# A two-layer graph network on one core: three column bands for the entries, W1 inside the stream, two bands of layer 2 gathered while the matrix streams

**Trace summary.** One profiled execution on the slowest core, in us unless ns is written; L12 is line 12 of the kernel. 1 busy time (PEld: TensorE's weight loads), 2 busy tenths in 40 slices (PEclk: granted clock), 3 DMA queues, 4 the chain that ended last, 5 costly groups with the idle time before them and its releaser, 6 DMA issues.

```text
span 1408.3 us, 21855 instructions
## 1 busy us (share of the span) xinstructions
PE 1058.5 (75%) x5297; PEld 692.5 (49%) x5297; DVE 1084.3 (77%) x5980; ACT 864.2 (61%) x1268; POOL 688.8 (49%) x918
## 2 busy tenths in 40 slices
PE   3788888877788878877878778878777857656565
PEld 1345455445454545544545545545444546555554
DVE  3578788878888878878878878887887666777775
ACT  6677677777767767768767767777775412222221
POOL 1344444444434444535443544444444348888884
PEclk9577778888878878879888889787987676787876
DMA  9999999999999999999999999999998013333332
GB/s 377 389 410 409 353 408 411 350 412 408 375 397 410 357 396 409 397 378 410 408 344 410 409 359 410 409 381 410 407 410 284 19 29 85 96 95 94 93 97 60
DMA packets 131897, 449.47 MB, mean 319 GB/s; under 512 B 35866, under 2 KB 86296, under 8 KB 91765
## 3 DMA queue, kind: packets, MB, share of 16 engines
q1 hardware_dynamic: 77108, 410.50, 73.0%
q0 software_dynamic: 20864, 22.14, 6.4%
q10 hardware_dynamic: 33792, 15.38, 3.8%
HBM read 442.92 MB, written 10.24 MB: 322 GB/s over the span
## 4 chain that ended last, share of the span: by engine, by line
DMA 45%; SPq 13%; POOL 12%; PE 12%; issue 11%; ACT 4%; DVE 2%; ACTq 0%; POOLq 0%; DVEq 0%
DMA adj_rows<-in_adj_dram 43%; POOL G L475 9%; SPq L341 8%; SPq L316 4%; ACT signs L688 4%; PE bank L522 3%; PE bank L557 3%; PE bank L560 3%; DMA feat<-in_x_dram 2%; PE bank L546 1%; POOL Gs L471 1%; POOL vix L469 1%; PE bank L596 1%; DMA G<-y_scratch,jix 1%; PE bank L551 0%
## 5 line engine op out<-in xcount | busy, mean ns | idle before, releaser
L688 ACT ACTIVATE signs<-adj_rows 128x2500 bf16<-128x2500 f32 (+1 forms) x316 | 720.9, 2281 | 144.1 <-DMA adj_rows<-in_adj_dram 141.1
L522 PE MATMUL bank<-signs,pow 128*128 128x500 bf16 (+1 forms) x1580 | 466.0, 434 | 217.6 <-ACT signs L688 215.7
L522 PEld LDWEIGHTS bank<-signs,pow 128*128 128x128 bf16 (+1 forms) x1580 | 144.3, 107 | 454.3 <-ACT signs L688 211.9
L448 POOL DMA_INDIRECT G<-in_L_gnn_item_feat_dram,jix x237 | 238.2, 1005 | 72.2 <-issue 72.2
L444 POOL DMA_INDIRECT vraw<-in_adj_dram,vix x237 | 225.8, 953 | 74.2 <-issue 74.1
L438 POOL TENSOR_TENSOR vix<-rel,tile_base 128x3 uint32<-128x3 uint32 x79 | 14.7, 186 | 492.6 <-DVE rel L946 460.1
L596 PE MATMUL bank<-M,G 128*128 128x128 f32 x474 | 116.1, 370 | 92.8 <-DMA G<-y_scratch,jix 53.2
L475 POOL DMA_INDIRECT G<-y_scratch,jix x158 | 152.9, 968 | 40.0 <-issue 31.0
L596 PEld LDWEIGHTS bank<-M,G 128*128 128x128 f32 x474 | 93.2, 265 | 107.6 <-issue 57.9
L557 PE MATMUL bank<-M,G 128*128 128x128 f32 x632 | 118.6, 351 | 0.0
L717 ACT COPY aggT<-bank 128x128 f32<-128x128 f32 x79 | 20.9, 265 | 154.7 <-PE bank L560 154.7
(11 more groups left out here) (145 smaller groups left out, 1922.5 us busy)
## 6 DMA issues: line engine op xcount, KB each, us to landing
adj_rows<-in_adj_dram SPq DMA_DIRECT2D x312, 1250.0 KB, 24.0
G<-in_L_gnn_item_feat_dram ACTq DMA_DIRECT2D x78, 64.0 KB, 7.8
y_scratch<-y ACTq DMA_DIRECT2D x78, 64.0 KB
G<-y_scratch SPq DMA_DIRECT2D x78, 64.0 KB
out_dram<-y ACTq DMA_DIRECT2D x78, 64.0 KB
feat<-in_x_dram SPq DMA_DIRECT2D x9, 512.0 KB, 25.7
vraw<-in_adj_dram,vix POOLq DMA_INDIRECT x237, 5.9
G<-in_L_gnn_item_feat_dram,jix POOLq DMA_INDIRECT x237, 6.0
```

Of the source, the lines that this page charges most:

```text
L448: pool.indirect_dma_start(G[pp][:, q, :], None, item, bass.IndirectOffsetOnAxis(ap=jix[pp][:, q:q + 1], axis=0), bounds_check=N - 1, oob_i ...
L522: last = nc.tensor.matmul(psM[pp][:, 0:CW], pow2[0:n, blk, :], signs[p][0:n, j * CW:(j + 1) * CW], start=(blk == 0), stop=(blk == NB - 1))
L688: nc.scalar.activation(signs[p][0:n, :], adj_rows[b][0:n, p * PW:(p + 1) * PW], ACT.Sign, accum_out=sgn[b][0:n, p:p + 1]).then_inc(s_sign[ ...
```

**Timings so far.**

- time, median of 3 runs: 1409.75 us (1409.29 to 1410.82)
- the profiled execution: 1409.86 us, span 1408.3 us
- PE / DVE / ACT / POOL busy over the span: 75% / 77% / 61% / 49%
- DMA busy share, slices 1 to 30 of 40: 0.8 to 0.9 and more
- DMA busy share, slices 31 to 40 of 40: 0.0 to 0.3
- POOL busy share, the last 7 slices: 0.8
- all DMA traffic: 449.47 MB

**Computes.**

```python
h = item @ W_item.T + b_item
x1 = layernorm(x + relu(adj @ h + x @ W_user.T + b_user))
d = adj.sum(axis=1) ** -0.5
A = d[:, None] * adj * d[None, :]
out = layernorm(x1 + relu(A @ x1 @ W1))
```

**Patch.** The entries of a tile go to three chunks by column: columns 6656 and up (band 0), 3328 to 6655 (band 1) and 0 to 3327 (band 2), so that a chunk of band 2 needs only the y of the first 26 tiles, and one of band 1 the first 52. Each x1 tile is multiplied with W1 in the stream, so y = d * x1 @ W1 is what is stored and gathered. From iteration 33 on, up to three y chunks an iteration (four once the loads are over) are gathered, multiplied and added to `zacc` in the same loop as the stream: by the schedule below 143 of the 237 chunks, 111 of them while tiles are still loaded. A final loop gathers the other 94, adds them on TensorE and normalizes in groups of four tiles. The matrix pieces have a ring of 7 (8 before) and the signs one of 3 (4 before); loops and waits are written out per tile. Layer 1's aggregation swaps its operands: the row sums come as a 129th column, and VectorE adds the diagonal's share where TensorE had a fourth matmul. The index list has -1 where there is no entry, and the gather skips such rows. The last rows of `x` are loaded with their group, before the last tiles. The fallback keeps its work and shares memory with the stream.

Cut to its core (removed functions stand above):

```diff
-GROUP = 4
 NB = 20
 PIECES = 4
 SLOTS = 16
 CH = 3
-RING = 4
-LAG = 7
-LAG2 = 7
+RING = 3
+ADJ_RING = 7
+SIGN_RING = 3
+EARLY = 3
+LATE = 4
+GRING = 8
+MRING = 4
+XT = 8
+OB = 4
 EXP_MASK = 0x7F800000
 LOW = -1.0e9
...
+    BT = (NT // 3, 2 * (NT // 3), NT)
+    THR = (BT[1] * P, BT[0] * P, 0)
+    LAST_TILE = (NT - 1, BT[1] - 1, BT[0] - 1)
...
+    early = []
+    listed_chunks = set()
+    for i in range(ITERS - 1):
+        room = EARLY if i < NT else LATE
+        now = []
+        for q in (2, 1):
+            for t in range(NT):
+                if len(now) < room and (t, q) not in listed_chunks and t <= i - 8 and LAST_TILE[q] <= i - 8:
+                    now.append((t, q))
+                    listed_chunks.add((t, q))
+        early.append(now)
...
+    rest_of = []
+    for t in range(NT):
+        rest = [(t, q) for q in (2, 1, 0) if (t, q) not in listed_chunks]
+        for c in rest:
+            chunk_of[c] = len(order)
+            order.append(c)
+        rest_of.append(rest)
...
+            def load(t):
+                n = height(t)
                 for p in range(PIECES):
+                    k = PIECES * t + p
+                    if k >= ADJ_RING:
+                        j = k - ADJ_RING
...
+            def load_group(g):
+                t0, t1 = g * XT, min((g + 1) * XT, NFULL)
+                sp.dma_start(diag[:, t0:t1], diag_view[:, t0:t1],
+                             allow_slow_non_contiguous=True).then_inc(s_diag[g % 2], 16)
+                sp.dma_start(xall[:, t0:t1, :],
+                             x[t0 * P:t1 * P, :].rearrange("(b p) d -> p b d", p=P)).then_inc(s_x[g % 2], 16)
+                if g == XG - 1:
+                    sp.dma_start(diag[0:REST, NFULL:NT], tail_view,
+                                 allow_slow_non_contiguous=True).then_inc(s_diag[g % 2], 16)
+                    sp.dma_start(xall[0:REST, NFULL, :], x[NFULL * P:N, :]).then_inc(s_x[g % 2], 16)
...
+            def gather_y(c):
+                t, q = order[c]
+                known = min((LAST_TILE[q] + 1) * P, N)
+                pool.wait_ge(s_L2, max(c - (GRING - 1), 0))
+                pool.indirect_dma_start(G2[c % GRING][:, :], None, y_dram[0:known, :],
+                                        bass.IndirectOffsetOnAxis(ap=jall[:, t * CH + q:t * CH + q + 1], axis=0),
+                                        bounds_check=known - 1, oob_is_err=False).then_inc(s_G2[c % GRING], 16)
...
+            for i in range(ITERS):
+                for t, q in early[i]:
+                    if LAST_TILE[q] > seen:
+                        seen = LAST_TILE[q]
+                        wait_stored(seen)
+                    gather_y(chunk_of[t, q])
+                t = i - 2
                 if live(t):
...
+            wait_stored(NT - 1)
+            for c in range(NEARLY, NT * CH):
...
+            def aggregate(t):
+                r = t % RING
+                pe.wait_ge(s_M, t + 1)
+                pe.wait_ge(s_G[r], 16 * CH * (t // RING + 1))
+                pe.wait_ge(s_aggv, t)
+                for q in range(CH):
+                    last = nc.tensor.matmul(psG, M[t % 2][:, q, :], G[r][:, q, :],
+                                            start=(q == 0), stop=(q == CH - 1))
+                last.then_inc(s_agg, 1)
...
+            def multiply_W1(t):
+                pe.wait_ge(s_x1c, t + 1)
+                pe.wait_ge(s_y, t)
+                nc.tensor.matmul(psW, x1T[:, :], W1sb[:, :], start=True, stop=True).then_inc(s_W1, 1)
+            def sum_chunk(c, n):
+                pe.wait_ge(s_M2, c + 1)
+                pe.wait_ge(s_G2[c % GRING], 16 * (c // GRING + 1))
+                pe.wait_ge(s_acc, c - n)
+                nc.tensor.matmul(psL[n], M2[c % MRING][:, :], G2[c % GRING][:, :],
+                                 start=True, stop=True).then_inc(s_L2, 1)
...
+            for t in range(NT):
+                pe.wait_ge(s_acc, NEARLY)
+                if t in bare:
+                    pe.wait_ge(s_scaled, bare.index(t) + 1)
+                pe.wait_ge(s_mread, NT)
+                pe.wait_ge(s_y, NT)
+                pe.wait_ge(s_u, max(t - (len(psL2) - 1), 0))
+                nc.tensor.matmul(psL2[t % len(psL2)], ident[:, :], zacc[:, t, :], start=True, stop=False)
+                for c in (chunk_of[c] for c in rest_of[t]):
+                    pe.wait_ge(s_M2, c + 1)
+                    pe.wait_ge(s_G2[c % GRING], 16 * (c // GRING + 1))
+                    nc.tensor.matmul(psL2[t % len(psL2)], M2[c % MRING][:, :], G2[c % GRING][:, :],
+                                     start=False, stop=(c == last_chunk[t])).then_inc(s_L2, 1)
...
+            def store_y(t):
+                r = t % RING
+                act.wait_ge(s_y, t + 1)
+                act.wait_ge(s_yst[r], stored(t - RING) if t >= RING else 0)
+                act.dma_start(y_dram[rows(t), :], zacc[0:height(t), t, :]).then_inc(s_yst[r], 16)
...
+            for t in range(NT):
+                act.wait_ge(s_L2, last_chunk[t] + 1)
+                nc.scalar.activation(zacc[:, t, :], psL2[t % len(psL2)], ACT.Relu, scale=scales[:, t, 0:1]).then_inc(s_u, 1)
+                if t % OB == 1 and t >= OB:
+                    std_of(batches[nstd])
+                    nstd += 1
+                if t % OB == 3 and t >= OB:
+                    normalize(nnorm)
+                    nnorm += 1
+            for b in range(nstd, len(batches)):
+                std_of(batches[b])
...
+            def add_diagonal(t):
+                r = t % RING
+                dve.wait_ge(s_agg, t + 1)
+                dve.wait_ge(s_own[r], 16 * (t // RING + 1))
+                if t % XT == 0:
+                    dve.wait_ge(s_diag[t // XT % 2], landed(t // XT))
+                dve.wait_ge(s_aggT, max(t - 1, 0))
+                dve.wait_ge(s_std, max(t - 1, 0))
+                nc.vector.scalar_tensor_tensor(out=agg[t % 2][:, 0:C], in0=own[r][:, :], scalar=diag[:, t:t + 1],
+                                               in1=psG, op0=ALU.mult, op1=ALU.add).then_inc(s_aggv, 1)
...
+            def scale_y(t):
+                dve.wait_ge(s_W1, t + 1)
+                nc.vector.tensor_scalar(zacc[:, t, :], psW, scales[:, t, 0:1], None, ALU.mult).then_inc(s_y, 1)
+            def scatter2(c):
+                t, q = order[c]
+                at = t * CH + q
+                dve.wait_ge(s_L2, max(c - (MRING - 1), 0))
+                nc.vector.tensor_scalar(M2[c % MRING][:, :], iota_e[:, :], rall[:, at:at + 1], vall[:, at:at + 1],
+                                        ALU.is_equal, ALU.mult).then_inc(s_M2, 1)
+            def add_chunk(c, n, many):
+                t, q = order[c]
+                dve.wait_ge(s_L2, c - n + many)
+                first = first_of[t] == (t, q)
+                if first:
+                    dve.wait_ge(s_yst[t % RING], stored(t))
+                else:
+                    dve.wait_ge(s_acc, chunk_of[first_of[t]] + 1)
+                if first:
+                    nc.vector.scalar_tensor_tensor(out=zacc[:, t, :], in0=zacc[:, t, :], scalar=diag[:, t:t + 1],
+                                                   in1=psL[n], op0=ALU.mult, op1=ALU.add).then_inc(s_acc, 1)
+                else:
+                    nc.vector.tensor_tensor(zacc[:, t, :], zacc[:, t, :], psL[n], ALU.add).then_inc(s_acc, 1)
+            def count_faults():
...
+            for i in range(ITERS):
+                chunks = [chunk_of[c] for c in early[i - 1]] if i else []
+                if live(i - 2):
+                    row_steps(i - 2)
+                if live(i - 6):
+                    norm(i - 6)
+                for c in chunks:
+                    scatter2(c)
+                if live(i - 1):
+                    find(i - 1)
+                if live(i - 2):
+                    entries(i - 2)
+                if live(i - 3):
+                    scatter(i - 3)
+                if live(i - 4):
+                    add_diagonal(i - 4)
+                if live(i - 5):
+                    residual(i - 5)
+                for n, c in enumerate(chunks):
+                    add_chunk(c, n, len(chunks))
+                if live(i - 6):
+                    scale_y(i - 6)
+                if i == NT + 6:
...
+            for t in range(NT):
+                while nscaled < len(bare) and bare[nscaled] <= t + 3:
+                    scale_own(bare[nscaled])
+                    nscaled += 1
+                while ahead < NT * CH and ahead <= last_chunk[min(t + 2, NT - 1)]:
+                    scatter2(ahead)
+                    ahead += 1
+                dve.wait_ge(s_u, t + 1)
+                link(nc.vector.tensor_tensor(xall[:, t, :], xall[:, t, :], zacc[:, t, :], ALU.add))
+                link(nc.vector.bn_stats(stats[:, :], xall[:, t, :]))
+                nc.vector.bn_aggr(moments[:, t, :], stats[:, :]).then_inc(s_var2, 1)
+                if t % OB == 2 and t >= OB:
```

(199 more changed lines are left out.)

805 lines of the change are left out of this document (323 added, 482 removed).

**Outcome.** Change in run time: +11.8%.

The changed kernel takes 1579.54 us (median of 4 runs, 1567.03 to 1603.79), the kernel before 1409.52 us (1406.12 to 1410.82): a ratio of 1.118, interval 1.111 to 1.125. It is slower by 12%, and the forecast was 7% faster. A run over 1.5% above the fastest of its kernel counts as slow and stays out of the ratios: here 1603.79 us, and 1487.41 us among the experiments.

What follows compares the result with a forecast made beforehand. It took DMA to bound the stream and GpSimd's gather issue layer 2. 1409.75 - 108 (tail) + 14 (drain) - 15 (seam) + 16 (stream) - about 6 (shorter end) gave 1311, rounded to 1310 us, range 1265 to 1350.

Steps and rivals of the forecast that it cites:

- The step that failed: Stream: DMA bounds it at 396 GB/s, TensorE 80% and VectorE 82% busy; 4.8 MB of early gathers lose 16 us.
- the prices: VectorE's work in layer 2's tail: a scatter at 0.34 us, an add and statistics near 0.29 each, about 1.3 a tile.
- the chunk sums and three sign buffers: Stream: a late gather could stall ScalarE and the loads, 1.5 us in 79 iterations, near 1420 us; slower had chance 0.06.
- The tail: Layer 2 after the stream: 94 gathers left, 120 us in place of 228, 108 saved; shorter end about 6 more.
- the 15 us for loading x's last rows earlier: Seam between stream and layer 2: the chain stands 29.30 us in that load; loading earlier saves 15 us.
- The drain from the last fold to the tail's first gather: Between stream and tail: 41 us before; two more iterations with four chunks each make it about 55, 14 lost.

**Why the prediction was wrong.**

**The main cause.** The forecast was 1310 us and the kernel took 1579.5, because the new instruction order of ScalarE closed a loop with TensorE that the forecast didn't look for. In each tile ScalarE's copy of the transposed aggregate stands ahead of the second sign pass, and its copies of two transposes ahead of the third; each waits for TensorE, which in turn needs that sign pass for its next fold. In the slow stretches one iteration took 17 to 21 us where the loads take 13.9, and DMA fell from 396 to 275 GB/s. With the copies moved behind the sign passes, and nothing else changed, the kernel took 1341.8 us, 5% less than before the change. Either move alone gave 1344 to 1346 us: the loss needs both turns in one loop. The kernel before had one such turn, the aggregate's copy ahead of the fourth sign pass, and hid it: the copy waited 2.2 us a tile, and DMA stayed at 1.00.

**The clock makes it large.** In the slow stretches TensorE's granted clock was 0.57 on the mean, near the lower of its two levels (1.2 GHz of 2.4), and a fold lasted 2.25 us for the most part instead of 1.23, which lengthened TensorE's side of the loop. In one iteration read in full TensorE idled 2.78 and 1.61 us ahead of two folds. When useless matmuls filled those gaps, the clock rose to 0.93 and the time fell to 1351.7 us, with the bad order left as it was; in a kernel that gathers no chunk of y in the stream they took it from 1882.7 to 1509.3 us. So the loop slows the clock and the slow clock lengthens the loop, and breaking either is enough. The Trainium skill, in "TensorE: Matmul & The Clock Gate", section "HAM oscillation — how this bites in real kernels", describes a matmul kernel whose clock falls in the wait for DMA in every tile, and advises a loop order that does more of TensorE's work before it waits. The runs here agree as to the order: with the copies moved the clock at 200 to 440 us was 0.89 in place of 0.57. That waits for another engine do it too is shown by these runs, not by the page.

**The step that failed** is the one that took the stream as bound by DMA and added 16 us for the bytes of the chunks gathered in it. By the forecast's terms the last fold would end near 1118 us; it ended at 1377. The step compared busy shares (80% and 82%) and summed the work of each engine, and the prices were right: VectorE's scatter matrices took 0.34 to 0.36 us where 0.34 was forecast. But a share leaves out in what order an engine reaches its work. What the forecast named as the way it could fail was the chunk sums and three sign buffers. Both fell: with four sign buffers (and six matrix pieces in flight) the time was 1575.0 us, and with no chunk in the stream the last fold came later still, at 1519 us, at a clock of 0.56 to 0.59 from 200 us on, where it had been 0.84 with three chunks an iteration. (The price set for that side, 1.5 us in each of 79 iterations, gives 1428 us and not 1420.)

**The tail was right.** The tail is what follows the stream, with the 94 gathers left to it. From its first gather to the end it took 134 us against 250: 116 us saved, where 108 and 6 had been forecast.

**Smaller terms, with the copies moved.** 1341.8 us is still 32 above the forecast, and the profiled run (1345.3) 35. Without early chunks (none gathered in the stream) the last fold ended at 1116.6 us, as before the change (1117), so the 15 us for loading x's last rows earlier were not there. That load sat on the chain until 1093.6 us, but without it the sign passes still waited for the last matrix loads until 1092.9 and 1096.0 us: the end of the matrix stands right beside it. (The stretch with DMA at 0.46, 1075 to 1100 us, which the forecast took as lying behind that load, for the most part lies in it.) With 111 chunks in the stream the last fold ended at 1146 us, 30 us later instead of the forecast 16. The drain from the last fold to the tail's first gather took 65 us where 55 were forecast; without chunks it takes 44. The tail was 4 us better than forecast.

What in the stream costs the chunks' 30 us isn't settled. Their 4.8 MB are 12 us at 396 GB/s; by the packet time of the gathers' DMA queue (20.79 MB in 5.3% of 1343.5 us) they would be 16, an estimate. The stretch 600 to 1040 us moved 382 to 384 GB/s in the kernels with early chunks that keep up with the loads, with DMA busy 98% of it, and 393 GB/s at 99% in the kernel without.

**What stays open.** Why the loads slowed only about 120 us into the stream was not tested. The rows show that the turns were slow at once: the first copy that waits stands at 72.7 us, and the first three copies of the aggregate 16.8 and 17.2 us apart. The clock was low ahead of them (0.54 at 40 to 60 us), and with the copies moved too (0.50); there it rose to 0.93 by 80 to 100 us, here it reached 0.74 and fell to 0.50 from 140 us. That the matrix pieces loaded ahead bridged the time between would fit, but is not shown.

**What to carry to other kernels.**

When two engines feed each other several times an iteration, write down both instruction orders and look for a wait that stands ahead of work the other engine needs next; put that work first and the wait behind it. Busy shares don't show such a loop, and a fair sum of work is no answer to it. When TensorE's granted clock falls together with the pace, look for a loop: filling its gaps with spare matmuls is a quick test (228 us here), and mending the order is the remedy that adds no work (238 us).

**What the runs showed of the hardware that I had not expected.**

- Added work made a kernel faster twice over, 1579.5 to 1351.7 us and 1882.7 to 1509.3 us, as the granted clock rose (0.57 to 0.93 and 0.59 to 0.92 in a stretch of the stream).
- One program held two paces in one execution: 275 GB/s at a clock of 0.57, and 384 GB/s at 0.84, with the same instruction order and only three chunks of y (each a gather, a scatter matrix, a product and an add) more an iteration.
- A gather of y issued from GpSimd takes 1.00 us and about 0.3 us of issue behind it, in the stream and in the tail alike, although a banded list holds only some 84 rows (an estimate: 20,000 entries in 237 lists). The gathers of y before, of 128 rows and without a bounds check, took 0.97.
